# A graph layer on one core: one node per partition in the last block, sums of rounds 2 and 3 put side by side, clears moved back, layer 2 of two early blocks in halves

**Trace summary.** The page is one execution under the profiler, slowest core; times in us unless marked ns, Lnnn a source line. Parts: engine busy times, 40 slices in busy tenths (PEclk is TensorE's granted clock), DMA queues, the critical chain, the costliest instruction groups (busy, mean ns, idle before and its releaser), DMA issues.

```text
span 205.8 us, 6846 instructions
## 1 busy us (share of the span) xinstructions
PE 193.6 (94%) x2580; PEld 166.7 (81%) x2580; DVE 131.8 (64%) x582; ACT 85.6 (42%) x187; POOL 44.5 (22%) x121
## 2 busy tenths in 40 slices
PE   5979699999999999999999999999998999999990
PEld 5668588887898898898887987988987988978990
DVE  2665948776778669577677777786782884853200
ACT  3324434643714713823634544337137137126030
POOL 6973022102210220222022022012202012200000
PEclk9999999999999999999999999999999999999997
DMA  6999999999999999999999999999998970010100
GB/s 210 380 375 376 361 374 377 377 374 384 385 377 385 377 372 392 377 379 389 376 392 377 381 386 377 371 347 372 348 376 311 299 250 12 3 52 0 51 24 21
DMA packets 44497, 62.49 MB, mean 304 GB/s; under 512 B 1796, under 2 KB 44168, under 8 KB 44462
## 3 DMA queue, kind: packets, MB, share of 16 engines
q1 hardware_dynamic: 44132, 61.66, 84.5%
q10 hardware_dynamic: 330, 0.36, 0.7%
HBM read 58.81 MB, written 3.20 MB: 301 GB/s over the span
## 4 chain that ended last, share of the span: by engine, by line
PE 82%; DMA 7%; POOL 3%; DVE 2%; ACT 2%; issue 1%; DVEq 0%; POOLq 0%
PE bank L916 22%; PE bank L850 20%; PE bank L887 17%; PE bank L897 16%; DMA edges<-in_edge_attr 6%; PE bank L861 4%; PE bank L871 2%; DMA hidden<-in_dst 2%; POOL aggT L390 1%; POOL rstd L370 1%; PE bank L843 1%; ACT hidden L448 1%; DVE aggT L617 1%; POOL var L365 1%; ACT xn L417 0%
## 5 line engine op out<-in xcount | busy, mean ns | idle before, releaser
L850 PE MATMUL bank<-edges,onehot 128*32 128x128 f32 x1656 | 52.5, 277 | 1.4 <-DMA edges<-in_edge_attr 0.9
L850 PEld LDWEIGHTS bank<-edges,onehot 128*32 128x32 f32 x1656 | 43.6, 110 | 8.2 <-issue 5.0
L617 DVE TENSOR_TENSOR aggT<-bank,aggT 128x32 f32 x277 | 35.7, 190 | 22.3 <-issue 10.3
L448 ACT ACTIVATE hidden<-bank,b_col 128x512 f32<-128x512 f32 (+2 forms) x56 | 34.2, 633 | 36.8 <-PE bank L897 36.7
L916 PE MATMUL bank<-w,hidden 128*128 128x128 f32 (+1 forms) x400 | 48.4, 278 | 0.0
L916 PEld LDWEIGHTS bank<-w,hidden 128*128 128x128 f32 (+1 forms) x400 | 45.8, 189 | 2.5 <-issue 2.2
L417 ACT ACTIVATE xn<-xs,shift,rstd 128x128 f32<-128x128 f32 (+1 forms) x50 | 21.8, 484 | 49.2 <-POOL shift L372 49.2
L365 POOL TENSOR_SCALAR var<-meanvar 128x2 f32<-128x2 f32 (+1 forms) x25 | 8.4, 334 | 128.2 <-DVE meanvar L544 128.1
L524 DVE TENSOR_TENSOR onehot<-relT,iota 128x384 f32<-128x384 f32 x69 | 34.5, 550 | 0.0
L897 PE MATMUL bank<-agg_hi,w_hi 128*128 128x512 f32 (+2 forms) x56 | 21.6, 385 | 1.6 <-DVE agg_lo L566 1.6
L887 PE MATMUL bank<-hT_hi,w_hi 128*128 128x512 f32 (+2 forms) x56 | 22.1, 394 | 0.2 <-DVE hT_lo L560 0.2
(11 more groups left out here) (101 smaller groups left out, 181.3 us busy)
## 6 DMA issues: line engine op xcount, KB each, us to landing
edges<-in_edge_attr SPq DMA_DIRECT2D x69, 768.0 KB, 10.6
xs<-in_x SPq DMA_DIRECT2D x21, 128.0 KB, 9.7
out_rows<-w SPq DMA_DIRECT2D x5, 256.0 KB, 10.1
out_rows<-outrow SPq DMA_DIRECT2D x5, 256.0 KB, 9.9
w<-in_L_gnn_W SPq DMA_DIRECT2D x3, 256.0 KB, 10.6
out_rows<-outrow SPq DMA_DIRECT2D x3, 128.0 KB, 8.4
xs<-in_x SPq DMA_DIRECT2D x1, 256.0 KB, 5.8
hidden<-in_dst SPq DMA_DIRECT2D x1, 192.0 KB, 3.1
```

What stands on the lines that cost most here:

```text
L448: nc.scalar.activation(hidden[:, t, 0:cols], hidden_of(s, t), ACT.Relu, bias=b1_col[:, t:t + 1]).then_inc(hidden_ready, 1)
L617: nc.vector.tensor_tensor(win, turn_ps[:, at:at + W], win, ALU.add).then_inc(agg_added, 1)
L850: ins = nc.tensor.matmul(sums_ps[t * W:(t + 1) * W, cols], onehot[:, hots, e, :], edges[:, slot, e * F:(e + 1) * F], start=(g == 0), stop= ...
```

**Old kernel.**

| what | before |
|---|---|
| median of 3 runs (lowest to highest) | 207.87 us (207.56 to 207.99) |
| the profiled execution's own time | 207.57 us |
| its span | 205.8 us |
| TensorE busy | 193.6 us (94%) |
| VectorE busy | 131.8 us (64%) |
| ScalarE busy | 85.6 us (42%) |
| GpSimd busy | 44.5 us (22%) |
| loads of edges, 69 of 768 KB | median 10.6 us from issue to landing |
| share of the chain that ended last | TensorE 82%, DMA 7%, GpSimd 3% |

**Computes.**

```python
# x (6250, 128), dst (106250,) sorted, edge_attr (106250, 128), W1 (256, 512), W2 (512, 128), all f32
def reference(x, src, dst, edge_attr, W1, b1, W2, b2):
    m = mean(x, axis=-1); v = var(x, axis=-1)
    h = maximum((x - m) / sqrt(v + 1e-5), 0.0)
    agg = segment_sum(edge_attr, dst, 6250)
    z = concatenate([agg, h], axis=1)
    return x + relu(z @ W1 + b1) @ W2 + b2
```

**Patch.** The last block lies on 106 partitions with one node each. Its normalisation, transpose and layer 2 then come once (`parts(b)` is 1), and its rows are stored by two transfers, of 96 and 10 rows. On TensorE rounds 2 and 3 are summed one behind the other, ahead of the turns of the bias rows and of the last columns, and six idle transposes go. GpSimd clears one rather than four pieces of `aggT` between the statistics of blocks 0 and 1, and the rest later. Layer 2 of blocks 1 and 2 is cut in two halves, with rounds of the next block between them. TensorE's wait for the read of the overrun row moves behind the sums of block 20. ScalarE and VectorE are reordered to match. The row of b2 and the row of ones lie in `hidden`. The path that runs again over wide windows, not taken here, is changed in the same way and left out, as are the helper slices.

```diff
...
@@ -63,7 +64,14 @@
         return min(rounds_by(b) * TILES, FULL) + (rounds_by(b) == NROUNDS)
 
     def width(b):
-        return NLAST // 2 if isinstance(b, int) and b == NB - 1 else P
+        return NLAST if isinstance(b, int) and b == NB - 1 else P
+
+    def parts(b):
+
+        return 1 if isinstance(b, int) and b == NB - 1 else 2
+
+    def nodes(b):
+        return width(b) * parts(b)
 
     ONES = 3
     NS = (NB + ONES) // 2
...
@@ -265,9 +273,9 @@
         chunks_v = edge_attr[0:FULL * CHUNK, :].rearrange("(c p g) f -> p c (g f)", p=P, g=G)
         rest_v = edge_attr[FULL * CHUNK:E, :].rearrange("(p g) f -> p (g f)", g=GR)
         x_v = x[0:(NB - 1) * BLOCK, :].rearrange("(b p j) f -> p b (j f)", p=P, j=2)
-        x_last_v = x[(NB - 1) * BLOCK:N, :].rearrange("(p j) f -> p (j f)", j=2)
+        x_last_v = x[(NB - 1) * BLOCK:N, :]
         out_v = out[0:(NB - 1) * BLOCK, :].rearrange("(b p j) f -> p b (j f)", p=P, j=2)
-        out_last_v = out[(NB - 1) * BLOCK:N, :].rearrange("(p j) f -> p (j f)", j=2)
+        out_last_v = out[(NB - 1) * BLOCK:N, :]
 
         block = ctx.enter_context(nc.Block())
 
@@ -299,7 +307,8 @@
                     done = stored_last if first_pass else stored
                     sp.dma_start(out_v[:, bs[0], :], rows[:, 0, :]).then_inc(done, 16)
                     sp.wait_ge(last_added, 1 if first_pass else 2)
-                    sp.dma_start(out_last_v, rows[0:width(NB - 1), 1, :]).then_inc(done, 16)
+                    sp.dma_start(out_last_v[0:LAST_CUT, :], rows[0:LAST_CUT, 1, 0:F]).then_inc(done, 16)
+                    sp.dma_start(out_last_v[LAST_CUT:NLAST, :], rows[LAST_CUT:NLAST, 1, 0:F]).then_inc(done, 16)
                 elif len(bs) == 1:
                     done = stored_one[s % 2] if first_pass else stored
                     sp.dma_start(out_v[:, s, :], rows[:, 0, :]).then_inc(done, 16)
...
@@ -391,9 +401,9 @@
 
             clear(0, 2)
             spread(0)
-            clear(2, 6)
+            clear(2, 3)
             spread(1)
-            clear(6, CLEARS)
+            clear(3, CLEARS)
             for b in range(2, NB):
                 spread(b)
 
@@ -413,15 +423,15 @@
                 act.wait_ge(rstd_ready, b + 1)
                 if b >= 2:
                     act.wait_ge(h_turned, b - 1)
-                for j in range(2):
+                for j in range(parts(b)):
                     ins = nc.scalar.activation(xn[0:w, par, j, :], xs[0:w, b, j * F:(j + 1) * F], ACT.Relu,
                                                bias=shift[0:w, par, j:j + 1], scale=rstd[0:w, par, j:j + 1])
                 ins.then_inc(xn_ready, 1)
 
             def h_out(b):
-                w = width(b)
+                n = nodes(b)
                 act.wait_ge(h_turned, b + 1)
-                nc.scalar.activation(hT_hi[:, b * BLOCK:b * BLOCK + 2 * w], tr_ps[:, 0:2 * w],
+                nc.scalar.activation(hT_hi[:, b * BLOCK:b * BLOCK + n], tr_ps[:, 0:n],
                                      ACT.Copy).then_inc(hT_hi_ready, 1)
 
             def copy_sums(k):
...
@@ -459,11 +470,11 @@
             h_out(0)
             normalise(1)
             h_out(1)
+            copy_sums(0)
+            round_w1(0)
             act.wait_ge(b2_spread, 1)
             nc.scalar.activation(b1_col[:, :], b1_ps, ACT.Copy).then_inc(b1_ready, 1)
             nc.scalar.activation(b2_all[:, :], b2_ps, ACT.Copy).then_inc(b2_ready, 1)
-            copy_sums(0)
-            round_w1(0)
             normalise(2)
             act.wait_ge(b1_ready, 1)
             for k in range(1, NB):
@@ -473,10 +484,10 @@
                 if not early:
                     copy_sums(k)
                 round_agg(k - 1, chunks_by(k - 1), place(k - 1), group_of(k - 1))
+                if k == 1:
+                    h_out(2)
                 if group1(k) is not None:
                     relu(group1(k), group1(k))
-                if k == 1:
-                    h_out(2)
                 if early:
                     copy_sums(k)
                 if k + 2 < NB:
...
@@ -586,7 +599,7 @@
                     nc.vector.tensor_tensor(rows[:, 0, :], out_ps[:, 0:2 * F], xs[:, bs[0], :],
                                             ALU.add).then_inc(out_added, 1)
                     dve.wait_ge(last_summed, 1 if n < NS else 2)
-                    nc.vector.tensor_tensor(rows[0:w, 1, :], last_ps[0:w, 0:2 * F], xs[0:w, bs[1], :],
+                    nc.vector.tensor_tensor(rows[0:w, 1, 0:F], last_ps[0:w, 0:F], xs[0:w, bs[1], 0:F],
                                             ALU.add).then_inc(last_added, 1)
                     return
                 if len(bs) == 1:
@@ -661,6 +674,7 @@
             build(0)
             relative(1, dstB, colB, relB)
             build(1)
+            turned_ab(0, rel_copied, 4 * TILES, P)
             stats(1)
             rest_of_w1(1)
             rest_of_h(0)
@@ -669,12 +683,11 @@
                                     ALU.min).then_inc(bases_ready, 1)
             build(2)
             build(3)
-            turned_ab(0, rel_copied, 4 * TILES, P)
             relative(2, dstC, colC, relC)
             relative(3, dstD, colD, relD)
-            rest_of_h(1)
             dve.wait_ge(rel_turned, 2)
             turned_ab(1, rel_copied)
+            rest_of_h(1)
             stats(2)
             dve.wait_ge(rel_copied, 2)
             build(4)
@@ -689,6 +702,8 @@
                 if k >= 3:
                     rest_of_h(k)
                 rest_of_agg(k - 1, k - 1, place(k - 1))
+                if k == 1:
+                    rest_of_h(2)
                 if 2 <= k <= EARLY:
                     finish(group2(k), group2(k))
                 if k == 1:
@@ -751,7 +766,6 @@
                     link(nc.vector.tensor_reduce(colD[:, 6:7], over[:, :], AX_X, ALU.max))
                     nc.vector.tensor_scalar(flag[:, :], colD[:, 6:7], 0.0, None, ALU.is_gt).then_inc(flag_ready, 1)
                 if k == 1:
-                    rest_of_h(2)
                     dve.wait_ge(bases_ready, 3)
                 bases = load_bases(k)
                 if k > EARLY and group2(k) is not None:
...
@@ -918,7 +933,8 @@
                         at += w
                     if ends and i == 0:
                         ins.then_inc(out_summed, 1)
-                ins.then_inc(last_summed if ends else out_summed, 1)
+                if last == 2:
+                    ins.then_inc(last_summed if ends else out_summed, 1)
 
             def idle(n, to):
                 for _ in range(n):
@@ -940,7 +956,7 @@
             pe.wait_ge(w1_ready, 1)
             layer1_h(0, 0)
             turn_x(1)
-            sum_rounds(0, 2, 3)
+            sum_rounds(0, 2, 4)
             pe.wait_ge(b1_landed, 16)
             pe.wait_ge(bases_ready, 1)
             nc.tensor.transpose(b1_ps, b1_row[:, :], ident[0:HT, 0:HT])
@@ -950,11 +966,9 @@
             pe.wait_ge(rel_ready, 4)
             turn_cd().then_inc(rel_turned, 1)
             turn_columns_bc(0).then_inc(bases_turned, 1)
-            sum_rounds(0, 3, 4)
-            pe.wait_ge(rel_copied, 2)
-            layer1_h(1, 1, 0, 2)
             pe.wait_ge(rel_copied, 3)
             turn_sums(0)
+            layer1_h(1, 1, 0, 2)
             pe.wait_ge(b1_ready, 1)
             pe.wait_ge(b2_ready, 1)
             layer1_h(1, 1, 2, 4)
@@ -964,27 +978,35 @@
                     pe.wait_ge(w2_landed, 16)
                     pe.wait_ge(rel_copied, 5)
                     pe.wait_ge(bases_ready, 2)
-                if k == FLAG + 1:
-                    pe.wait_ge(over_read, 1)
                 if k == 1:
                     sum_rounds(1, 0, 1)
-                    idle(6, tr_ps)
+                    turn_x(2)
                     pe.wait_ge(w1_ready, 2)
                     layer1_agg(0, 0, 1)
-                    sum_rounds(1, 1, 2)
-                    turn_x(2)
-                    sum_rounds(1, 2, 4)
-                    layer1_h(2, 2)
+                    sum_rounds(1, 1, 4)
+                    layer1_h(2, 2, 0, 2)
                     turn_sums(1)
+                    layer1_h(2, 2, 2, 4)
                 elif k <= EARLY:
-                    layer2(two, two)
+                    if k == 2:
+                        layer2(two, two)
+                    else:
+                        layer2(two, two, 1, 2)
                     sum_rounds(k, 0, 2)
                     layer1_agg(one, one, blocks_of(one)[-1] + 1)
                     sum_rounds(k, 2, 4)
                     turn_x(k + 1)
+                    layer2(one, one, 0, 1)
                     turn_sums(k)
+                elif k == EARLY + 1:
+                    layer2(two, two, 1, 2)
+                    sum_rounds(k)
+                    turn_sums(k)
+                    turn_x(k + 1)
                 else:
                     sum_rounds(k)
+                    if k == FLAG + 1:
+                        pe.wait_ge(over_read, 1)
                     if two is not None:
```

(65 more changed lines are left out.)

**Effect.** Run time went down by 1.5%.

The kernel after took 204.78 us (median of 4 runs, 204.36 to 206.25) against 207.93 us before (4 runs, 207.56 to 208.63): 3.15 us less, a ratio of 0.9845 with a 95% interval of 0.9802 to 0.9887. The forecast was 206.3 us, range 205.3 to 207.2; the gain is twice the 1.55 us of the sum. The profiled execution took 204.72 us, its span is 202.8 us.

The account below looks back on a forecast made before the run. From about 14 us TensorE was taken as the bound, except for a queued edge load landing at 47.66 us. Terms -0.1 - 0.5 - 0.1 - 1.0 - 0.1 + 0.25 = -1.55 us took 207.87 to 206.3 us, range 205.3 to 207.2.

Parts of the forecast that it names:

- the queued load of round 17: Edge load landing at 47.66 us: TensorE waits 0.4 us, earlier work only lengthens that wait, later savings count in full.
- the last sum: VectorE's final sum at the kernel's end: 128 elements per partition instead of 256, forecast -0.1 us.
- 8 matmuls of layer 2: At the kernel's end, 8 of 16 narrow matmuls go, costing by columns of w2, not by nodes: -1.0 us.
- the wait for the overrun row: TensorE's 0.5 us wait, behind 47.66 us, is moved behind three rounds and goes: -0.5 us.
- the early part: Before 47.66 us: fewer clears before block 1's normalisation, no idle transposes, half layers filling waits; 0.1 us kept.
- the store becomes two, on smaller rows: Kernel's final store: a second issue of 0.28 us stands behind the first, costing +0.2 to +0.3 us.
- The last block is transposed once, not twice: Last block, behind 47.66 us: one transpose instead of two, forecast -0.1 us.
- The miss downwards: Loads up to 47.66 us come sooner after all, so up to 1 us of early gain is kept; no separate chance.
- the size of the lead: TensorE should come some 2 us sooner to the loads of 40 to 48 us and wait there.
- The way to the other side: Idle TensorE around 45 us gets a lower clock and small stores land a microsecond later: 208.7 us; slower given 0.05.

Follow-up runs that it names:

- the early part alone: Kernel before with rounds 2 and 3 summed consecutively, clears later, idle transposes gone, layer 2 of blocks 1 and 2 halved: 207.86 us, ratio 1.001.

**Why the prediction was wrong.**

The forecast was a gain of 1.55 us; the gain was 3.15 us. The direction held, and so did the claim that what TensorE wins ahead of the queued load of round 17 is lost in a wait and what it wins behind it counts in full. But the time fell below the range, because one term of the sum had the wrong sign and one was too small.

- **The main cause of the measured time is the shorter way through the last block.** In the two traces the last sum of VectorE starts 2.03 us sooner and the kernel ends 3.0 us sooner (202.8 against 205.8 us). Of that, 1.0 us are 8 matmuls of layer 2 that go, 0.84 us a last store that ends sooner, 0.36 us the transposes and what stands behind them, 0.13 us a shorter last sum; 0.58 us more is the wait for the overrun row, moved away, and 0.09 us came from ahead of block 5's third round. The last block alone, with neither the early part nor that wait changed, took 206.06 us against 207.56, though its profiled execution had lost 0.93 us to a lower clock.

- **The step that failed: "the store becomes two, on smaller rows: +0.2 to +0.3".** Measured, from the end of the last sum to the end of the span, it was 4.5 us before, 3.7 us after. I had priced the issue and taken the flight of the data as equal. It is not: before, 53 rows of 1 KB took some 3 us, at 26 GB/s or less in most slices. With full engines the core moves 375 GB/s, of which 1/16 is 23 GB/s, and the packets of those 3 us add up to 3.0 us of one engine. So one DMA engine of 16 carried the last store, one row after the other. The Trainium skill, "DMA: Bandwidth & Descriptors", section "Why a DMA increments its semaphore by 16 and not by 1", has the rule: a transfer uses the largest number of engines up to 16 that divides its slowest dimension. 53 is prime and gives 1, 106 gives 2, 96 gives 16 and 10 gives 10. By that rule the trace agrees: 26 GB/s or less for 53 rows, mostly 36 to 66 GB/s for 106 rows in one transfer, and, if 16 of the small packets at the end belong to the store of 128 rows before, 1, 2 and 26 small packets for 53 rows, for 106 rows and for 96 and 10.

- **But it is not the cut into 96 and 10 that brings the gain.** With one transfer of 106 rows the way from the last sum to the end took 2.9 us, with 96 and 10 it took 3.5 to 3.7 us, and with the old 53 rows cut into 48 and 5 it took 4.2 us. What the cut wins in flight it loses again in issues. Behind the last issue SyncE waited 3.6 us before, 2.0 us with one transfer of 106 rows and 1.5 us in the kernel after. But in the kernel after, the first of the two issues took 1.20 us (0.70 us in two other kernels with the same store) and the second began only at 200.38 us, 1.55 us after the last sum's start. In the old store cut in two, the last five rows of 1 KB landed one at a time over 1 us, which no issue explains and which stays open. The kernel with one transfer took 204.27 us, no slower than the change; its interval does not show it faster. The same 53 KB on two engines in place of one won most of the flight, at no extra issue. My own theory for that run, that 106 rows on few engines would be 0.3 to 0.8 us slower, fell with this.

- **"The last block is transposed once, not twice: -0.1".** It was 0.36 us up to the end of the last round. In the chains of the kernel before and of the kernel after it is two pieces of nearly equal size, the transposes of the last block and the layer on sums behind them:

```profile
183.93 0.26 PE bank L871 x2
184.18 2.96 PE bank L897 x12
...
183.25 0.09 PE bank L885
183.34 2.78 PE bank L911 x12
```

The same four lengths stand in every trace looked at, the first two with the old last block and the other two with the new. So both pieces belong to the last block's layout; why the second shrank is not shown. Right in kind, too small by 0.26 us.

- **The early part brings nothing, as forecast.** Alone it took 207.86 us against 207.56, ratio 1.001 (0.9982 to 1.0038). The load of round 17 landed between 47.5 and 47.9 us in all four traces with full loads that waited for it (before, after, the early part alone, and the kernel after with one last transfer), with the DMA engines full (about 375 GB/s) from 5 us on. The miss downwards that I had named, that these loads come sooner and up to 1 us of the early gain is kept, is not what brought the time below the range: 0.09 us was kept. In the kernel with one transfer of 106 rows TensorE was 1.08 us further ahead at 21 us than in the kernel after, and it waited 1.51 us for that load. With half of each partition's bytes of rounds 8 to 17 left out, the early part ended block 5's rounds 1.5 us sooner than with full loads, and the kernel was 0.5 us faster by medians than the kernel before with the same bytes left out, though the intervals overlap. What I had wrong is the size of the lead: I had said 2 us. At the first layer on sums it was 0.26 us (22.21 against 22.47 us), since the clears now run while VectorE works (below). Three clears lead to block 1's normalisation, not the two I had counted, though the three that moved behind it were counted right. And some of the rest was lost to one-hots (0.7 us) and sums (0.5 us) ahead of the load.

- **The wait for the overrun row, 0.5 us forecast,** was worth 0.58 us between the traces and 0.62 us in the trace with that wait put back alone, which took 205.78 us. The 8 matmuls were forecast at 1.0 us and measured 1.0, the last sum at 0.1 and 0.13.

- **The way to the other side,** a lower granted clock from the longer waits around 45 us, did not come: the profiled execution after has a clock of 1.00 throughout. The clock fell elsewhere: between 15 and 25 us of the kernel with the last block alone changed (0.54 and 0.77 in the two stretches of 5 us), where it cost 0.93 us up to block 5, and between 15 and 20 us (0.66) in both kernels with half of the bytes left out, with and without the early part. Whether the early part makes this rarer is open: alone, its 10 runs had a mean clock of 0.988 to 1.000, the kernel before beside it 0.985 to 1.000. Nor did the two small stores land later; they ended sooner.

**What to carry to other kernels.**

Look at what the last transfer of a kernel is made of, not only at its bytes: if the DMA rate in the last slices is one sixteenth of the full rate, one engine may carry it, and a layout with another number of rows can shorten the end at no extra issue. Cut such a store in two only if the flight saved is longer than the second issue; here one transfer of 106 rows ended sooner after the last sum than 96 and 10. And work that is won ahead of a queued load is kept only from the last such load on: find the last wait for a load, and price what lies behind it in full and what lies ahead of it at nearly nothing.

**What the runs showed of the hardware.**

**GpSimd's clears held up VectorE.** With the clears moved later, five of them ran beside VectorE's differences. From the timeline of the kernel after, 8 to 24 us:

```profile
11.09 3.72 POOL L400 MEMSET aggT<- 128x832 f32 x5
...
12.37 2.64 DVE L635 TENSOR_SCALAR relC<-hidden,colC 20x384 f32<-20x384 int32 x1
```

The same operation took 0.41 us in the kernel before, where no clear ran beside it, and 3.83 us in the early part alone. It took 0.41 us in all five traces looked at with the old order and 1.90 to 3.83 us in all six with the new one. The Trainium skill, "SBUF — State Buffer", section "Who interferes with whom", says that GpSimd and VectorE share one pair of ports, that a VectorE operation in a 2-port mode contends for it, and that whichever is issued first keeps it for its whole instruction. The trace agrees in kind, and the block lasted longer than one clear of 0.74 us: 2.2 us more in the kernel after is the time of three. That this operation ran in a 2-port mode is not shown.

**Half of the partitions, half of the rate.** Loads to partitions 0 to 63 alone moved 213 GB/s with full DMA engines, where loads to 128 partitions moved 374; leaving out partitions shortened nothing. Leaving out half of each partition's bytes did shorten the loads: between 25 and 45 us, in the kernel before, those of 384 KB took 4.5 us from issue to landing in the median, where loads of 768 KB took 11.4 us with nothing left out.

**The same store on more engines.** In one transfer each, 53 rows of 1 KB went at about one sixteenth of the full rate (26 GB/s or less in most slices, of 375) and 106 rows of 512 B at about two sixteenths (mostly 36 to 66 GB/s).
